# One-hot numbers in PSUM, and moved work, in a fused attention and expert kernel

**Trace summary.** How to read it: one execution, slowest core, us unless ns; L and a number is a source line. 1 busy time by engine, 2 the same in 40 slices (tenths; PEclk the granted TensorE clock), 3 DMA queues, 4 the chain that set the end, 5 groups by cost and what they waited for, 6 DMA issues and landing times.

```text
span 440.6 us, 10899 instructions
## 1 busy us (share of the span) xinstructions
PE 397.9 (90%) x4212; PEld 328.4 (75%) x4212; DVE 257.4 (58%) x585; ACT 229.3 (52%) x449; POOL 222.3 (50%) x353
## 2 busy tenths in 40 slices
PE   6899899998898999769787899999998989999886
PEld 2578787877687888658565777778996867899775
DVE  6657757669677443443665675756654553565443
ACT  3475657557364431323567455665845554564521
POOL 3658587696927080021863353456665463453310
PEclk9999999999699555556999899999999998999999
DMA  8562541615412312000033333000033333004602
GB/s 234 162 217 40 193 160 65 223 24 203 129 72 58 142 50 85 1 1 0 0 132 132 132 131 132 0 0 3 2 137 126 131 132 132 2 0 150 210 24 73
DMA packets 14401, 42.32 MB, mean 96 GB/s; under 512 B 912, under 2 KB 9616, under 8 KB 11792
## 3 DMA queue, kind: packets, MB, share of 16 engines
q1 hardware_dynamic: 14352, 41.64, 27.8%
HBM read 28.01 MB, written 13.63 MB: 95 GB/s over the span
## 4 chain that ended last, share of the span: by engine, by line
PE 44%; issue 3%; DVE 3%; POOL 1%; DVEq 0%
PE ps L1318 7%; PE ps L1319 7%; PE ps L1320 7%; PE ps L1458 4%; PE ps L1397 4%; PE ps L1400 3%; PE ps L1435 3%; PE ps L1398 3%; PE ps L1414 2%; PE ps L1306 2%; PE ps L1404 1%; PE ps L1405 1%; DVE gated L1009 1%; POOL h_ring L535 0%; DVE slots L986 0%
## 5 line engine op out<-in xcount | busy, mean ns | idle before, releaser
L582 POOL TENSOR_TENSOR gated_lo<-gated,gated_hi 128x240 fp32r<-128x240 f32 (+1 forms) x144 | 94.9, 684 | 108.9 <-ACT gated_hi L706 108.7
L1009 DVE TENSOR_TENSOR gated<-ps,silu 128x480 f32<-128x480 f32 (+1 forms) x96 | 57.7, 602 | 56.2 <-PE ps L1320 22.7
L715 ACT ACTIVATE silu<-ps 128x480 f32<-128x480 f32 (+1 forms) x72 | 37.9, 526 | 70.0 <-PE ps L1320 68.5
L1318 PE MATMUL ps<-slots,w_parts 128*128 128x480 f32 (+1 forms) x168 | 66.4, 395 | 2.6 <-DVE gated L1009 1.6
L644 ACT ACTIVATE probs_t<-ps 128x1024 f32<-128x1024 f32 x32 | 32.8, 1024 | 64.4 <-PE ps L1205 64.4
L1319 PE MATMUL ps<-slots,w_parts 128*128 128x480 f32 (+1 forms) x168 | 61.9, 368 | 0.0
L1320 PE MATMUL ps<-slots,w_parts 128*128 128x480 f32 (+1 forms) x168 | 61.7, 367 | 0.0
L851 DVE TENSOR_REDUCE row_max<-ps 128x16 f32<-128x1024 f32 x32 | 39.2, 1224 | 37.0 <-PE ps L1196 37.0
L1201 PE MATMUL ps<-qx,kx 32*128 32x128 f32 x512 | 58.3, 344 | 0.5 <-issue 0.5
L706 ACT CAST gated_hi<-gated 128x480 fp32r<-128x480 f32 (+1 forms) x96 | 52.4, 546 | 5.4 <-DVE gated L1009 3.7
L1196 PE MATMUL ps<-kx,qx 32*128 32x128 f32 x512 | 50.3, 326 | 2.6 <-issue 1.5
(11 more groups left out here) (119 smaller groups left out, 831.8 us busy)
## 6 DMA issues: line engine op xcount, KB each, us to landing
w_parts<-w_kept SPq DMA_DIRECT2D x12, 1408.0 KB, 6.0
w_kept<-w_parts SPq DMA_DIRECT2D x8, 1408.0 KB, 9.0
w_raw<-in_weights SPq DMA_DIRECT2D x8, 704.0 KB, 5.1
x_all<-in_x SPq DMA_DIRECT2D x8, 256.0 KB, 5.8
ctx_ring<-in_ctx_t SPq DMA_DIRECT2D x8, 256.0 KB, 6.1
out<-x_all SPq DMA_DIRECT2D x8, 256.0 KB, 3.5
aug_raw<-in_aug SPq DMA_DIRECT2D x1, 256.0 KB, 5.0
late_sb<-in_late SPq DMA_DIRECT2D x1, 146.0 KB, 4.1
```

Source lines behind the costliest of these rows:

```text
L582: ins = g.tensor_tensor(gated_lo[i % 2][:, c, cols], gated[:, q % RING, cols], gated_hi[i % 2][:, c, cols].bitcast(F32), ALU.subtract)
L715: s.activation(silu[:, c % 2, 0:n], ps[:, c % 2, 0:n], ACT.Silu).then_inc(s_si, 1)
L1009: v.tensor_tensor(gated[rows, q % RING, 0:n], ps[rows, bank, 0:n], silu[rows, c % 2, 0:n], ALU.mult).then_inc(s_gt, 1)
L1318: mm(to, w_parts[:, slot, 1, cols], hi, start=True, stop=False)
```

**Old kernel.**

| | us |
|---|---|
| median of three runs | 442.92 |
| the three runs | 442.44, 442.92, 459.47 |
| the profiled execution | 442.71 |
| its span in the profile | 440.6 |
| TensorE busy (matmul) | 397.9 (90%) |
| VectorE busy | 257.4 (58%) |
| ScalarE busy | 229.3 (52%) |
| GpSimd busy | 222.3 (50%) |

**Reference program.**

```python
x = x + attention(layernorm(x), ctx, ctx)        # softmax over 64 keys, output product, biases
h = layernorm(x)
probs = softmax(h @ gate_w.T)                    # 8 experts
_, chosen = top_k(probs, 2)
count = cumsum(one_hot(chosen))                  # place of each token in its expert's queue
mask = one_hot(place, 21)[..., 1:]               # places 1 to 20
dispatch = einsum('bsm,bsec->ebcm', h, mask)     # gather tokens to their places
out = (silu(dispatch @ w1) * (dispatch @ w3)) @ w2
x = x + einsum('ebcm,bsec->bsm', out, probs * mask)
```

**Patch.** The numbers 1 to 20 that a one-hot compares with are copied once, at step 8, into a free corner of PSUM bank 6. The six one-hots inside the loop read them there instead of in SBUF. As TensorE also writes bank 6, it waits for these readings before its transposes of maxima in those steps. The routing operations of the first part stand in other steps, the use of its counts stands behind the maximum of step 24, and the count product behind that step's scores. Gathers beside the expert tiles stand at chunks 1 and 3 instead of 2 and 3. The residual sum at chunk 3 stands ahead of the gate product instead of behind it. The last tile's down products stand ahead of one of the turns of rows.

```diff
+        place_numbers = ps[:, 6, 3 * P:3 * P + CAP]
+        NUMBERS = 8
+        HOT = {24: 0, 26: 1, 28: 2, 30: 3, 31: 4, 32: 5}
...
-            if CHUNKS - GATHERS.get(i, 0) <= c:
-                return PARTS[1][0] + sum(GATHERS.get(k, 0) for k in range(i)) + c - (CHUNKS - GATHERS[i])
+            if c % 2 == 1 and i in GATHERS:
+                return PARTS[1][0] + sum(GATHERS.get(k, 0) for k in range(i)) + c // 2
...
-            def one_hot(n):
+            def one_hot(n, numbers=cv["place"]):
...
+                dve.wait_ge(s_nums, 1)
...
-                                cv["place"].unsqueeze(1).unsqueeze(1).to_broadcast(wide_units), ALU.is_equal
+                                numbers.unsqueeze(1).unsqueeze(1).to_broadcast(wide_units), ALU.is_equal
...
-                if t == 24:
-                    route(0, 5)
                 if i in (2, 3) and m >= 1:
                     add_residual(2 * (m - 1) + i - 2)
                 if t < STEPS:
                     maximum(t)
+                if t == 24:
+                    route(0, 5)
                 if 0 <= t - 1 < STEPS:
                     split_maxima(t - 1)
+                if t == NUMBERS:
+                    v.tensor_copy(place_numbers, cv["place"]).then_inc(s_nums, 1)
...
-                if t in (19, 20, 21, 22):
-                    route(0, t - 19)
-                if t == 22:
-                    route(0, 4)
+                for k in {19: (0,), 20: (1,), 22: (2, 3), 23: (4,)}.get(t, ()):
+                    route(0, k)
...
-                if t in (24, 26, 28, 30, 31, 32):
-                    one_hot({24: 0, 26: 1, 28: 2, 30: 3, 31: 4, 32: 5}[t])
+                if t in HOT:
+                    one_hot(HOT[t], place_numbers)
...
+                    if c == 3 and i - 1 in SUMS and SUMS[i - 1] % 4 == 2:
+                        add_experts(SUMS[i - 1] // 4)
                     gate_part(i, c)
                     if c == 0:
                         last_low_part(i - 1)
-                    if c == 3 and i - 1 in SUMS and SUMS[i - 1] % 4 == 2:
-                        add_experts(SUMS[i - 1] // 4)
...
                 used(pe, s_mtc, t)
+                if t == NUMBERS:
+                    pe.wait_ge(s_nums, 1)
+                if t in HOT:
+                    pe.wait_ge(s_oh, HOT[t] + 1)
...
-                    pe.wait_ge(s_on, 21)
+                    pe.wait_ge(s_on, 22)
...
                     pe.wait_ge(s_mtc, STEPS)
+                    pe.wait_ge(s_oh, len(HOT))
...
-                if t == 24:
-                    count_chosen(0)
...
                     scores(t)
+                if t == 24:
+                    count_chosen(0)
...
             turn_rows(BESIDE)
+            down(NT - 1)
             turn_rows(BESIDE + 1)
             add_up(BESIDE - 1)
-            down(NT - 1)
```

More of the change, by code:

```diff
@@ L230, in build @@
         s_fill = sem("warm_operand_ready")
+        s_nums = sem("place_numbers_ready")
         s_zero = sem("diagonals_cleared")
```

**Effect.** The edit saved 6.3% of the run time.

The changed kernel takes 417.95 us (median of four; 411.93 to 418.48) against 442.68 us. The profiled execution took 417.61 us. Some executions of most versions hold extra half-clock spells in the loop, so from here on ratios use the undisturbed times alone, those near the fastest of a version. For the change the ratio is 0.9373, with a 95% interval of 0.922 to 0.9526: faster, by more than forecast.

What follows compares the result with a forecast made beforehand. The prediction took TensorE as the loop's bound, at half clock from 141 to 206 us. From 442.9 us it took 3 (one-hot), 12 (clock), 2 (routing) and 1 (end): about 425 us, range 415 to 441.

Steps and rivals of the forecast that it cites:

- The moved gathers and residual sums are near zero: Gathers beside the expert tiles and VectorE's residual sums: moving them was claimed to change the time by near zero.
- The clock, 12 us: Loop, 141 to 206 us: TensorE's 65 us at half clock shrink to 47 to 50; of some 16 us, 12 counted.
- The strongest way to the other side: Loop: clock falls one or two steps later and stays low, only direct stalls saved; 438 us, within 2%; chance of same 0.23.
- The one-hot near 0.5 us, 3 us back: Loop's second one-hot, 3.54 us beside GpSimd's weight low parts: near 0.5 us with numbers in PSUM, 3 us back.
- The waits for the slots copies: TensorE, 130 to 225 us: 6.9 us in three waits for VectorE's copies of gathered slots, the first from the slow one-hot.
- Routing, 2 us: Loop: routing moves away from the copy for the next projection, where TensorE waited 2.9 us; 2 to 3 us saved.
- The end, 1 us: Kernel's end: the last down products fill a 1.23 us wait of TensorE; 1 us saved.

**Why the prediction was right and wrong.**

The direction was right, the sum was not. The prediction added 3 us for a slow one-hot in the loop, 12 for TensorE's clock behind it, 2 for the routing and 1 for the end, and put the moved gathers and residual sums at nothing: 18 us, 425 us, 415 to 441. About 25 us came, mostly from elsewhere; the median of 417.95 us lies near the lower edge of the range, and the 414.8 us that the ratio of 0.9373 stands for just below it.

The main cause is that each moved operation had held TensorE up at a wait of its own, and behind several of these waits the granted clock fell as well. The largest single one is the residual sum of VectorE, which had stood behind a gate product that waits for ScalarE's silu: put back behind the gate product alone, it costs 9.2 us again over three tiles; moved alone in the kernel before, it saves 8.9 us of the expert tiles. Next come the gathers beside the tiles (5.1 us of lead between the traces; 8.4 us when put back, with a fall of the clock in the first tile that the kernel before did not have), the routing (3.9 us of lead, 4.5 when put back) and the one-hot's operand in PSUM (5.0 us of lead at that place, 3.0 to 3.4 us when put back). The order at the end gave 0.6 us of lead and was not tried alone. Put back one at a time, with the 0.6, the parts add up to about 26 us against the 24.8 of all together; that is partly luck, as the gathers cost more so than they had given and the operand less, and some 2 us of the loop's lead are assigned to no part.

- **"The moved gathers and residual sums are near zero": the step that failed.** They gave 14 of the 24.8 us, 5.1 and 9.0. For the residual sums the evidence stood in the profile of the kernel before: three waits of TensorE's add-up, 6.0 us in all, marked "issue" because the profile saw no releaser. The add-up's code waits for the residual sum, and it started 0.10 us after that sum's end. For the gathers it stood there as a wait of 2.15 us at tile 2 for VectorE's copy of gathered slots, with a granted clock of 0.83 from 244 to 254 us behind it. The prediction weighed the waits of TensorE, the bound engine, in the loop and at the end, and not between.
- **"The clock, 12 us": mis-sized.** The prediction had the slow one-hot bring down the clock for 65 us, and let it hold for a good part of them once the one-hot was fast. It was fast, and the clock fell again after stretches in which TensorE was busy 1.28, 1.52 and 1.32 of each 2 us; the half-clock spell shrank from some 65 to 51 us. Other waits of TensorE stood in these steps (0.72 us before 141.69, 1.16 before 144.68). Routing apart, the loop gave about 6 us and not 15: about 3 in place of the 12, beside the 3 of the one-hot. The strongest way to the other side that the prediction named, a clock that falls one or two steps later, is what happened; its 438 us did not come, as the gain lay in the tiles.
- **"The one-hot near 0.5 us, 3 us back": right.** With the numbers back in SBUF it took 3.30 us beside GpSimd against 0.47 us, and the kernel's span grew by 3.0 us. The prediction read from a copy of slots, 0.48 us at 140.94 in the kernel before, that operations reading PSUM are not slowed; that copy stood behind GpSimd's run, which ended at 140.67. The changed kernel's copy at 133.92, 0.49 us within that run, shows it.
- **The waits for the slots copies, of which the first was put down to the slow one-hot: misplaced.** The three ended at 181, 191 and 222 us, and the one-hot had stood at 137. The longest, 3.6 us, was still 3.5 us after the change. Behind the slow one-hot TensorE stood idle for 1.11 us before the next scores, not 3.
- **Routing, 2 us: right in kind, too small.** With the routing put back the 2.9 us wait returned and the clock stood at 0.50 from 116 to 120 us; together 4.5 us. Only the wait had been counted.
- **The end, 1 us:** 0.6 us.

**What to carry to other kernels.**

Go through every wait of the bound engine in every stage, and where the profile marks one "issue", read in the code which semaphores that instruction waits for and look for an operation that ends just before it starts. A short operation that another engine waits for should not stand in its list behind one that itself waits for a third engine. Price such a wait with the slower matmuls behind it, and do not count on a clock coming back when only one of several waits goes.

**What the runs showed of the hardware.**

- With the numbers back in SBUF, the one-hot, a VectorE operation with both inputs in SBUF, lost not one GpSimd instruction's time but the rest of a whole series: it stood from 133.10 to 136.40 us, while six GpSimd instructions in a row ran from 131.08 to 136.06. The Trainium skill says under SBUF — State Buffer, SBUF: two separate sides, that the shared ports are an exclusive lock held for a whole instruction. Here the wait lasted over several instructions (four of them took 3.61 us together).
- With the residual sums put back, the clock fell behind the waits of 2.1 us at tiles 13 and 15 (a mean of 0.72 over 6 us, so in part at the lower of its two levels, 1.2 GHz and not 2.4), and the lag grew by 3.4 and 3.7 us; at tile 21, with a wait of 1.8 us, it stayed at 1.00 and the lag grew by 1.9. In the dense tiles the clock was back at 1.00 in the next 6 us, while in the changed kernel's loop it stayed at 0.50, the lower level, for 50 us.
- Whether the clock falls is not settled by the program alone. In the loop the kernel with the residual sums put back has the changed kernel's code, and yet its profiled execution ran at half clock where the other kept 1.00, from 52 to 54 us, and it came 3.4 us late to step 12. Busy time by stretch, first the changed kernel, then that one:

```profile
50.00:52.00 2.00, 1.25 (x19) 1.13 (x19) 0.57 (x2) 0.28 (x1) 1.82 (x4) 1.00 0.02 8
52.00:54.00 2.00, 1.77 (x39) 1.50 (x37) 1.76 (x7) 2.00 (x5) 2.00 (x5) 1.00 0.05 12
```

```profile
50.00:52.00 2.00, 1.64 (x18) 1.52 (x19) 0.98 (x1) 0.56 (x1) 1.82 (x5) 0.73 0.02 4
52.00:54.00 2.00, 2.00 (x25) 1.67 (x25) 1.60 (x11) 2.00 (x6) 2.00 (x3) 0.50 0.03 8
```

What decides it stays open, and so does the changed kernel's one execution of 411.93 us (mean granted clock 0.947 against 0.937), of which there is no trace.
